# Self attention: the attention product and the turn of the probabilities placed right behind the scores in every step

## The diff under test

In `schedule` of the self attention, the calls of `attend` and `tail` move from the end of a step to just behind `head`, ahead of `qk_split`, `dense_part`, `norm` and `project`. All five engines walk the same function. `tail` is the transposes on TensorE (three steps late), the copies on ScalarE (three steps late), the reciprocals on VectorE and the scaling on GpSimd (both one step late). The calls at the head of a step (`project_out`, `late`, `norm_out`, `att_out`) stay where they are.

```diff
                         att_out(b - 1, (n - ATT_LAG - 1 + HS) // HG, 1 - par)
                     head(b, n)
+                    if n % HG == ATT_LAG % HG and n >= ATT_LAG:
+                        attend(b, (n - ATT_LAG) // HG, par)
+                    elif n % HG == ATT_LAG % HG and before:
+                        attend(b - 1, (n - ATT_LAG + HS) // HG, 1 - par)
+                    if n >= lag:
+                        tail(b, n - lag)
+                    elif before:
+                        tail(b - 1, n - lag + HS)
                     if n in SPLIT_NOW:
                         qk_split(b, SPLIT_NOW[n])
...
                     if before and 0 <= n - OUT_AT < 2 * TT:
                         project(b - 1, (n - OUT_AT) // 2, (n - OUT_AT) % 2)
-                    if n % HG == ATT_LAG % HG and n >= ATT_LAG:
-                        attend(b, (n - ATT_LAG) // HG, par)
-                    elif n % HG == ATT_LAG % HG and before:
-                        attend(b - 1, (n - ATT_LAG + HS) // HG, 1 - par)
-                    if n >= lag:
-                        tail(b, n - lag)
-                    elif before:
-                        tail(b - 1, n - lag + HS)
```

## The program it belongs to

```python
x_norm = _ln(x, norm1_w) * (1 + sc_msa) + sh_msa
q1, k1, v1 = qkv(x_norm[:, :n])      # rotary embedding on q and k, n = 256
q2, k2, v2 = qkv(x_norm[:, n:])
q, k, v = (concatenated along the tokens)
s = einsum('bqhd,bkhd->bhqk', q, k) / sqrt(HD)
s = where(mask, s, finfo.min)
a = softmax(s, axis=-1)
self_out = einsum('bhqk,bkhd->bqhd', a, v).reshape(b, s, d) @ attn_out_W
x = x + g_msa * self_out
```

## Baseline

| | us |
|---|---|
| time, median of 3 runs | 2709.57 (2706.79 to 2710.13) |
| the profiled execution's own time | 2709.89 |
| its span | 2708.2, mean granted TensorE clock 0.96 |
| scores of the self attention, first to last start | 586.4 to 1494.0 |
| in 900 to 1100 us: TensorE, VectorE, ScalarE, GpSimd busy | 192.41, 128.15, 149.09, 125.44 of 200 |

### Profiler output for the unedited kernel

One profiled execution on the slowest core, in us unless ns is written; L12 is line 12 of the kernel. 1 busy time (PEld: TensorE's weight loads), 2 busy tenths in 40 slices (PEclk: granted clock), 3 DMA queues, 4 the chain that ended last, 5 costly groups with the idle time before them and its releaser, 6 DMA issues. The chain is left out here.

```text
span 2708.2 us, 45389 instructions
## 1 busy us (share of the span) xinstructions
PE 2485.3 (92%) x13712; PEld 1858.5 (69%) x13712; DVE 1555.7 (57%) x4076; ACT 1262.4 (47%) x2712; POOL 999.8 (37%) x1234
## 2 busy tenths in 40 slices
PE   7789999768999999999998699999699999999997
PEld 4367676456776767767675467776478888888886
DVE  3168787556666566666665377777455424442442
ACT  1155555248687777868777345454241111111110
POOL 0024444336666566665665224444301101110111
PEclk9889999979999999999999889999899999999999
DMA  9511221243232332323232212212232001100100
GB/s 274 147 64 57 79 76 57 76 132 93 77 86 73 95 98 62 106 67 93 71 93 79 67 56 69 97 66 85 73 115 78 20 31 50 51 19 32 50 35 16
DMA packets 129476, 207.43 MB, mean 77 GB/s; under 512 B 39902, under 2 KB 40671, under 8 KB 129263
## 3 DMA queue, kind: packets, MB, share of 16 engines
q1 hardware_dynamic: 119023, 171.36, 22.0%
q0 software_dynamic: 10240, 33.56, 3.3%
HBM read 115.87 MB, written 38.65 MB: 57 GB/s over the span
## 5 line engine op out<-in xcount | busy, mean ns | idle before, releaser
L1374 DVE CUSTOM_DVE_ANT_0 s_scores<-s_ps_score,s_mask_add 128x512 f32<-128x512 f32 x512 | 334.3, 687 | 276.6 <-PE s_ps_score L1443 273.0
L1258 POOL TENSOR_SCALAR s_probs<-s_probs,s_inv 128x512 f32<-128x512 f32 x512 | 348.4, 693 | 310.6 <-DVE s_inv L1381 309.2
L1301 ACT ACTIVATE s_probs<-s_scores,s_low_score 128x512 f32<-128x512 f32 x512 | 366.1, 717 | 83.0 <-DVE s_low_score L1374 64.2
L1623 ACT ACTIVATE m_hid<-m_ps_hid,m_b 128x512 f32<-128x512 f32 x128 | 88.3, 690 | 572.8 <-PE m_ps_hid L104 535.5
L1310 ACT COPY s_probs_t<-s_ps_turn 128x512 f32<-128x512 f32 x512 | 271.5, 581 | 138.6 <-PE s_ps_turn L1453 138.6
L798 POOL TENSOR_TENSOR x_probs<-x_probs,x_inv 128x308 f32<-128x308 f32 x256 | 194.7, 764 | 328.1 <-DVE x_inv L906 326.5
L1453 PEld LDWEIGHTS s_ps_turn<-ident,s_probs 128*128 128x128 f32 x2048 | 236.1, 143 | 109.2 <-issue 58.0
L1453 PE MATMUL s_ps_turn<-ident,s_probs 128*128 128x128 f32 x2048 | 275.7, 279 | 37.3 <-ACT s_probs_t L1310 37.3
L850 ACT ACTIVATE x_probs<-x_scores 128x308 f32<-128x308 f32 x256 | 118.0, 461 | 333.3 <-DVE x_scores L916 332.2
L1651 DVE CAST m_hh<-m_hid 128x512 fp32r<-128x512 f32 x128 | 54.3, 424 | 371.9 <-ACT m_hid L1623 371.9
L1595 POOL TENSOR_TENSOR m_res<-m_res,m_gated 128x512 f32<-128x512 f32 x32 | 41.4, 1295 | 486.0 <-DVE m_gated L1664 485.4
(11 more groups left out here) (165 smaller groups left out, 5356.1 us busy)
## 6 DMA issues: line engine op xcount, KB each, us to landing
s_stack<-s_high_part SPq DMA_DIRECT2D x512, 64.0 KB, 2.0
x_after_cross<-x_res POOLq DMA_DIRECT2D x64, 256.0 KB, 2.3
norm_x<-x_after_cross SPq DMA_DIRECT2D x16, 1024.0 KB, 8.0
s_stack<-s_with_cos SPq DMA_DIRECT2D x256, 64.0 KB, 2.0
p_w<-L_xcond_adaLN_W SPq DMA_DIRECT2D x9, 1024.0 KB, 14.5
norm_x<-x SPq DMA_DIRECT2D x8, 1024.0 KB, 5.4
x_res<-x SPq DMA_DIRECT2D x8, 1024.0 KB, 5.1
s_res<-x_after_cross SPq DMA_DIRECT2D x8, 1024.0 KB, 6.8
```

The lines of the kernel that those rows point to most:

```text
L1258: pool.tensor_scalar(tile, tile, inv[:, n % PR:n % PR + 1], 0.0, ALU.mult, ALU.add).then_inc(probs_done.sem, 1)
L1301: act.activation(probs[:, n % PR, :], scores[:, n % 2, :], ACT.Exp, bias=low_score[:, n % PR:n % PR + 1], scale=-1.0, accum_out=sums[:, n ...
L1374: dve.tensor_tensor_reduce(scores[:, n % 2, :], score_ps[n % 2][:, :], mask_add[:, 2 * half + n % 2, :], 1.0, BIG, ALU.add, ALU.min, low_s ...
```

## A guess before measuring

TensorE was taken to set the pace in self attention, ScalarE close behind. New waits of 64 us, less 15 us for earlier reciprocals and possible overlap, gave 45 us net: 2755 us, slower by 1.7%, range 2712 to 2795 us.

## On the chip

Run time went up by 1.8%.

The kernel with the change takes 2756.9 us (median of 4 runs, 2751.79 to 2758.09) against 2708.83 us for the kernel before in the same series: a ratio of 1.0175, 95% interval 1.0157 to 1.0192. It is slower by 48 us; 2755 us was forecast.

The account below looks back on a forecast made before the run.

Parts of the forecast that it names:

- The mechanism: Self attention, TensorE: an ordinary step's copies end 3.98 us after its scores; next turn, before at 4.65, would start at 3.27.
- The sum of new waits: Self attention: 6 us of waits on copies plus 2 us from delayed masks per entry; eight entries make 64 us.
- Late rotary work: VectorE, some three steps an entry: dense results finish a turn (0.79 us) later, so rotary work delays masks, 2 us.
- the gain set against the waits: Earlier reciprocals on VectorE: 15 us back from the turn's 37.6 us wait for GpSimd's scaling and VectorE's 13.2 us norm wait.
- overlap: Self attention: new waits may overlap with waits of before, so 45 us net was taken; some 4 us for this.
- The way to the other side: ScalarE's copies move forward with the earlier turn, no new wait, most of 37.6 us goes: 2680 us; faster had 0.15.

## Review

### Why the prediction was right, and where it was not

The main cause of the 48 us (2756.9 against 2708.8 us): TensorE now comes to the turn and to the attention product before ScalarE has copied out the turn of the step before, since ScalarE makes those copies only after that step's exponentials. (The turn is TensorE's transpose of the probabilities; the attention product multiplies four heads' turned probabilities with the values.) Its waits for the copies grew by 40 us, from 47.0 to 87.2 us. With ScalarE's copies moved ahead of the exponentials in the steps without a product, and TensorE's changed order kept, the kernel took 2701.6 us, 0.2% faster than before (ratio 0.9967 to 0.9994), and these waits fell from 87.2 to 11.8 us.

Point by point:

- The mechanism held. The prediction said that the copies end 3.98 us after their scores, that the old order had filler in front of their readers, and that the new one asks for them at about 3.3 us. In the profile after, a turn in a plain step starts 0.75 us after its scores, when the first copy is out, and the step takes 3.05 us instead of 2.72; where the mask is late too, the next turn waits 0.75 us. Putting TensorE's order back alone took the time from 2756.9 to 2720.2 us, and TensorE's order alone, with all other engines as before, gave 2754.4 us.
- The sum of new waits, 8 us an entry (one of the 8 sequences, with steps 0 to 31) or 64 us in all, was too high in its parts. It took 1.2 us for each of five groups of four steps that have little other work, and 2 us for rotary work that delays the masks. The five groups that this fits (steps 0 to 3, 12 to 15, 20 to 31) grew by 4.9 us in all, with the rotary work in it. The waits do not add: the product of step 23 was to wait 0.8 us and does not wait, since TensorE has already waited in step 22, which grew from 2.72 to 3.66 us. Moving only the turn, or only the steps with a product, gave 2753.5 and 2752.5 us, nearly the whole loss each.
- Late rotary work (VectorE's, on a dense result that now finishes right before the next scores) cost less than said: with it placed behind the masks the kernel took 2746.0 us, 11 us less; 2 us an entry had been set, 16 us in all.
- Not foreseen: the norm's steps. Steps 16 to 19 were in no term of the sum, yet they grew by 1.5 us an entry, 12 of the 48 us. Here ScalarE also writes out the normed input, its copies are later still, and the product of step 19 waits 2.56 us for them.
- The step that failed is the gain set against the waits, "I give 15 us back for that", for the earlier reciprocals. Its main row was read by its name: the turn's weight loads stood idle 37.6 us, ended by GpSimd's scaling as the profile has it. But in none of these 42 waits had the needed scaling ended less than 0.3 us before, and 28.1 of the 37.6 us ended within 0.2 us after a copy of ScalarE's, which empties the tile that the turn writes. In the longest, 2.58 us in step 18, the scaling had been done for 3.0 us. An earlier scaling could not shorten such waits. And it cost something elsewhere: with TensorE's order put back and the other engines' order as changed, TensorE waited 47.3 us for the copies, as before, but the kernel took 2720.2 us, 11.5 above before. The reason is that GpSimd's scaling and the split on VectorE now run at the same time. With the whole change the scaling grew from 693 to 770 ns on average and the split from 693 to 1060 ns in the median, while VectorE's wait on the norm's cast fell from 13.2 to 4.7 us. With TensorE's order changed too, this cost nothing that can be told from noise (2756.9 against 2754.4 us).
- The nearness of the number was partly luck. The forecast took 64 us of waits less 15 for the gain and some 4 for overlap, 45 us. The waits were put too high by 12 us (64 against about 52, by 6.5 us an entry), and the gain is not there; the two errors cancelled.
- The way to the other side (ScalarE's copies move forward with the turn, so that no new wait arises) did not come about by itself: ScalarE's wait on the turn fell from 138 to 44 us while its copies stayed behind the exponentials. It came about once its order was changed as well.

What stays open: the steps with a product kept exponentials first in the run that took 2701.6 us, and step 19 still took 8.16 us there against 6.72 before; whether another order helps there was not tried. Nor was ScalarE's new order with TensorE's old one, so how much it would gain without the change is not known. And moving the turn alone cost 45 us with only 17.6 us of new waits on the copies; TensorE's busy time grew by 17.3 us there, and what made it grow is open.

### What to carry to other kernels

When one loop body is walked by several engines in order, moving a consumer ahead of filler takes that filler away as cover for its producer; compare, from one set of rows, when the consumer would now ask (here 3.3 us after the scores) with when the producer ends (3.98), and look at what the producer stands behind in its own queue. Reorder the producer's queue together with the consumer's: the same move lost 1.75% with the copies behind the exponentials and gained 0.2% with them in front. New waits along one chain can cover each other, so they need not add: here 64 us were counted and about 52 came, and each half of the move cost nearly as much as the whole. And before a wait is priced by the engine that its row names, check in the timeline that this engine's work had not long been done.

### What the runs showed of the hardware

GpSimd and VectorE slowed each other where their operations met. The split on VectorE (`s_with_cos<-s_with_cos,s_high_part`, two inputs and the output in SBUF), by its tile, before and then after (x count, min/median/max in ns):

```profile
L1367 DVE TENSOR_TENSOR s_with_cos<-s_with_cos,s_high_part x64: 691/693/1658, 567.8 to 1456.9; 128x512 f32<-128x512 f32 x64
```

```profile
L1367 DVE TENSOR_TENSOR s_with_cos<-s_with_cos,s_high_part x64: 691/1060/1666, 564.9 to 1503.6; 128x512 f32<-128x512 f32 x64
```

GpSimd's scaling, before and then after:

```profile
L1258 POOL TENSOR_SCALAR s_probs<-s_probs,s_inv x512: 682/692/859, 593.7 to 1498.0; 128x512 f32<-128x512 f32 x171
```

```profile
L1258 POOL TENSOR_SCALAR s_probs<-s_probs,s_inv x512: 682/694/1642, 589.7 to 1545.0; 128x512 f32<-128x512 f32 x171
```

With only TensorE's order changed, and so the reciprocals behind the split again, the medians are 693 and 696 ns, the longest scaling 862. The Trainium skill, "SBUF — State Buffer", section "SBUF: two separate sides", says that a VectorE operation with two SBUF inputs and a GpSimd operation that reads SBUF exclude each other on a shared pair of ports, the later one waiting out the other; the rows agree in the sum: with only TensorE's order put back, a split beside two scalings (1.36 us together) took 2.04 us, its own 0.69 and about theirs. By the recorded starts it was the split that came first, though (839.73 against 839.86 us), and still it waited, so these rows do not settle which of the two gives way.

TensorE's clock fell to half in the norm's steps of both kernels, in different work. Granted clock (the column before the last two) in two stretches of before, and four of after:

```profile
875.00:876.00 1.00, 0.13 (x1) 0.16 (x2) 1.00 (x3) 1.00 (x4) 1.00 (x2) 0.50 0.40 98
...
882.00:883.00 1.00, 1.00 (x24) 0.47 (x16) 0.00 (x0) 0.00 (x0) 0.00 (x0) 1.00 0.07 12
```

```profile
893.00:894.00 1.00, 0.31 (x2) 0.00 (x0) 0.52 (x1) 1.00 (x3) 1.00 (x2) 1.00 0.35 84
894.00:895.00 1.00, 0.00 (x0) 0.00 (x0) 0.83 (x3) 1.00 (x5) 0.74 (x1) 0.50 0.48 117
...
900.00:901.00 1.00, 1.00 (x8) 1.00 (x6) 0.00 (x0) 0.35 (x1) 0.00 (x0) 0.58 0.33 80
901.00:902.00 1.00, 1.00 (x7) 0.82 (x6) 0.00 (x0) 1.00 (x3) 0.00 (x0) 1.00 0.52 127
```

Around the fall TensorE worked in short bursts between waits (1.6 and 2.2 us before; 1.6, 1.7 and 2.6 us after). In the kernel before, the slow stretch (a granted clock of 0.50, that is 1.2 GHz; 874.6 to 881.5 us) meets a turn, scores and dense products; after (894.0 to 900.8 us, as long) it meets the product, which takes 3.64 us in place of 1.93:

```profile
895.87 3.64 PE L1464 MATMUL s_ps_att<-s_probs_t,s_vals 128*32 128x256 f32 x32 [2.56 <-ACT s_probs_t L1310]
```

So step 19 alone (6.72 us before, 9.26 after) looks worse than it is: part of that time was spent in step 18 before (4.32, now 3.27), and the two together grew by 1.5 us. The Trainium skill, "TensorE: Matmul & The Clock Gate", Part 1, says that the gate that follows TensorE's activity knows only 1.2 and 2.4 GHz, and that it gives the lower one when TensorE idles; the rows agree on the levels, values between standing only where a change falls inside the stretch (0.58 at 900).
